# Input loads of a macaron block spread over the queues of SyncE and ScalarE

## What was changed

SyncE keeps the even weight chunks, w_qkv and the rotary table. ScalarE issues x, the odd weight chunks and w_o at the head of its program, ahead of its first activation. No other engine's program is changed, and the transfers have the same size.

```diff
@@ scalar
+            e.dma_start(x[:], hidden).then_inc(x_in, 16)
+            for c in range(1, NCHUNK, 2):
+                e.dma_start(chunk_in(c), chunk_source(c)).then_inc(w_in[c], 16)
+            e.dma_start(wo[:], w_o).then_inc(wo_in, 16)
             magnitudes(0)
             magnitudes(1)
@@ sync
-            for c in range(NCHUNK):
-                src = w_fc[c] if c < NPAIR else w_proj[c - NPAIR]
-                e.dma_start(chunk_in(c), src).then_inc(w_in[c], 16)
-                if c == 0:
-                    e.dma_start(x[:], hidden).then_inc(x_in, 16)
+            for c in range(0, NCHUNK, 2):
+                e.dma_start(chunk_in(c), chunk_source(c)).then_inc(w_in[c], 16)
             e.dma_start(wqkv[:], w_qkv).then_inc(wqkv_in, 16)
             e.dma_start(rope_sb[:], rope).then_inc(rope_in, 16)
-            e.dma_start(wo[:], w_o).then_inc(wo_in, 16)
```

More of the change, by code:

```diff
@@ L175, in chunk_in, with chunk_source @@
             return wproj[:, 2 * (c - NPAIR):2 * (c - NPAIR) + 2, :]
+        def chunk_source(c):
+            return w_fc[c] if c < NPAIR else w_proj[c - NPAIR]
         def chunk_out(c):
```

## What the kernel has to compute

```python
def _ternary_weight(w, group_size):        # group_size 64
    wb = w.astype(bfloat16); wg = wb.reshape(-1, group_size)
    scale = clip(mean(abs(wg), axis=-1, keepdims=True), 1e-08, None)
    q = clip(round(wg / scale), -1.0, 1.0)
    return (q * scale).reshape(w.shape)

def ffn(x, W_fc, W_proj):                  # 256 -> 1024 -> 256
    h = square(relu(x @ ternary(W_fc).T))
    return rms_norm(h) @ ternary(W_proj).T

x = x + 0.5 * ffn(layernorm(x), W_fc, W_proj)
x = x + attention(layernorm(x), Wq, Wk, Wv, Wo)   # 16 heads of 16, 4 kv heads, rotary
x = x + 0.5 * ffn(layernorm(x), W_fc, W_proj)
```

## Where the time went without the edit

| | before |
|---|---|
| time, median of 3 runs | 73.94 us (73.87 to 80.33) |
| profiled execution: its time / span of the slowest core | 73.89 us / 72.0 us |
| spans of the 8 cores | 70.8 to 72.0 us |
| mean granted PE clock of the 8 cores | 0.953 to 1.000 |
| busy share PE / VectorE / ScalarE / GpSimd | 87% / 66% / 63% / 26% |
| input queue (q1): packets, MB, share of 16 engines' span | 2016, 3.29 MB, 16.4% |
| PE clock in 40 slices of the span | 9999755589999... (tenths; 9 to the end) |
| DMA busy in 40 slices | 18979982000... (tenths; 4 in the last) |

### Profiler output for the unedited kernel

The page is one execution under the profiler, slowest core; times in us unless marked ns, Lnnn a source line. Parts: engine busy times, 40 slices in busy tenths (PEclk is TensorE's granted clock), DMA queues, the critical chain, the costliest instruction groups (busy, mean ns, idle before and its releaser), DMA issues.

```text
span 72.0 us, 1673 instructions; the slowest of 8 cores (70.8 to 72.0 us)
## 1 busy us (share of the span) xinstructions
PE 62.9 (87%) x664; PEld 50.0 (69%) x664; DVE 47.5 (66%) x119; ACT 45.4 (63%) x92; POOL 18.6 (26%) x27
## 2 busy tenths in 40 slices
PE   1983497999999998978999999999999799999940
PEld 0320423988899897956879959868667699999930
DVE  4979759999989858288499643929005060888550
ACT  5161979479999923778989865766831417995000
POOL 5902406477443630305249200000000000000210
PEclk9999755589999999999999999999999999999999
DMA  1897998200000000000000000000000000000004
GB/s 7 271 132 246 322 344 263 99 0 9 0 0 0 0 14 0 0 0 5 0 0 0 0 0 9 0 0 0 0 0 0 9 0 0 0 0 9 0 1 145
DMA packets 2023, 3.39 MB, mean 47 GB/s; under 512 B 352, under 2 KB 608, under 8 KB 2016
## 3 DMA queue, kind: packets, MB, share of 16 engines
q1 hardware_dynamic: 2016, 3.29, 16.4%
HBM read 3.03 MB, written 0.26 MB: 46 GB/s over the span
## 4 chain that ended last, share of the span: by engine, by line
PE 61%; ACT 16%; DVE 14%; DMA 4%; issue 2%; DVEq 0%
PE ps L263 8%; PE ps L275 7%; PE ps L415 6%; PE ps L434 6%; PE ps L391 5%; PE ps L406 5%; DMA wfc<-w_fc 4%; ACT u L555 4%; ACT uh L557 3%; ACT r L553 3%; PE ps L340 3%; PE ps L465 3%; PE ps L370 3%; PE ps L480 2%; ACT prob L542 2%; DVE ul L740 2%
## 5 line engine op out<-in xcount | busy, mean ns | idle before, releaser
L891 POOL TENSOR_TENSOR w<-prob,w_signed 128x512 fp32r<-128x512 bf16 x8 | 9.3, 1161 | 11.9 <-DVE prob L722 11.9
L836 DVE TENSOR_REDUCE nmax<-ps 128x2 fp32r<-128x512 f32 x16 | 10.1, 683 | 2.4 <-PE ps L391 2.4
L622 ACT ACTIVATE prob<-ps 128x512 f32<-128x512 f32 x16 | 9.0, 598 | 2.9 <-PE ps L415 2.9
L896 POOL TENSOR_TENSOR gain<-ms,neg_half 128x2 f32<-128x2 f32 x2 | 1.4, 714 | 28.8 <-DVE on_diag L750 28.8
L275 PE MATMUL ps<-w,uh 128*128 128x256 f32 x32 | 8.4, 301 | 0.2 <-DVE ul L740 0.2
L263 PE MATMUL ps<-xh,w 128*128 128x256 f32 x32 | 8.4, 346 | 0.0
L218 PE MATMUL ps<-filler 128*128 128x512 bf16 x16 | 6.5, 536 | 1.4 <-DVE filler L764 1.4
L275 PE MATMUL ps<-w,ul 128*128 128x256 f32 x32 | 7.7, 278 | 0.0
L553 ACT ACTIVATE r<-ps 128x512 f32<-128x512 f32 x8 | 4.7, 592 | 3.6 <-PE ps L263 3.3
L263 PE MATMUL ps<-xl,w 128*128 128x256 f32 x32 | 6.8, 296 | 0.0
L740 DVE TENSOR_TENSOR ul<-u,uh 128x512 fp32r<-128x512 f32 x8 | 6.3, 786 | 0.7 <-ACT uh L557 0.3
(11 more groups left out here) (100 smaller groups left out, 129.0 us busy)
## 6 DMA issues: line engine op xcount, KB each, us to landing
wfc<-w_fc SPq DMA_DIRECT2D x4, 256.0 KB, 5.6
wproj<-w_proj SPq DMA_DIRECT2D x4, 256.0 KB, 7.2
wqkv<-w_qkv SPq DMA_DIRECT2D x1, 384.0 KB, 8.4
x<-hidden SPq DMA_DIRECT2D x1, 256.0 KB, 3.3
wo<-w_o SPq DMA_DIRECT2D x1, 256.0 KB, 7.4
y<-x SPq DMA_DIRECT2D x2, 128.0 KB, 1.8
rope_sb<-rope SPq DMA_DIRECT2D x1, 16.0 KB, 7.7
```

The costliest lines, as they stand in the source:

```text
L622: e.activation(prob[:, :, w, :], halves(ps[:, ST_BANK[w % NST], :]), ACT.Exp, scale=HD ** -0.5).then_inc(a["exp_done"], 1)
L836: e.tensor_reduce(nmax[:, hp, t, :], halves(ps[:, MAX_BANK[m % NMAX], :]), AX.X, ALU.max, negate=True).then_inc(a["max_done"], 1)
L891: e.tensor_tensor(chunk_out(c), halves(w_mark[:, c, :]), halves(w_signed[:, c, :]), ALU.mult).then_inc(tern_done, 1)
```

## Forecast, written ahead of the run

The prediction took one chain, begun when ScalarE can start chunk 0, to bound the kernel; a start 1.0 to 1.6 us later, middle 1.3, with nothing behind shortened, gave 73.94 + 1.3 = 75.2 us, range 74.2 to 76.2.

## On the chip

Slower: a run takes 3.6% more time than it did.

| | before | after |
|---|---|---|
| time, median of 4 runs | 73.92 us (73.87 to 80.33) | 76.53 us (76.45 to 76.75) |
| ratio, 95% interval | | 1.0364 [1.0322, 1.0405]: slower |
| profiled execution: its time / span of the slowest core | 73.89 / 72.0 us | 76.75 / 74.9 us |
| spans of the 8 cores | 70.8 to 72.0 us | 72.3 to 74.9 us |
| input queues: MB, share of 16 engines' span | 3.29 MB, 16.4% | 1.72 MB, 9.0% and 1.57 MB, 6.7% |

The execution of 80.33 us is a slow one; the ratio compares fast executions alone.

A forecast was written before the change was run, and what follows sets the result against it.

The forecast's parts named there:

- the right chain: Kernel start: chunk 0 lands, ScalarE takes magnitudes at 3.83 us, then PE and VectorE alternate without a gap to first hidden matmuls.
- the right sign: Whole kernel: the change makes it later, 73.94 + 1.3 = 75.2 us; faster was given 0.07, slower 0.40.
- a loss within 2%: Whole kernel: a time up to the 2% bound of 75.42 us, close to the forecast's middle; chance 0.53.
- the start of the first magnitudes sets everything behind it: ScalarE at the start: magnitudes of chunk 0 start 1.0 to 1.6 us later, middle 1.3, and the chain hands on nearly all.
- ScalarE's own load: ScalarE's head: six issues fill about 2.8 to 3.4 us, the table load adds 1.28; free at 4.8 to 5.4 us.
- whichever side of the issues it stood: ScalarE's head: the 1.28 us table load adds to the six issues whether put ahead of or behind them.
- chunk 0 should land at 4.0 to 4.6 us, hidden behind the issues: First weight chunk: sharing DMA engines with x, then chunk 1, it lands then instead of 3.80 us, while ScalarE still issues.
- later chunks don't matter: Chunks behind chunk 0: landing earlier buys nothing; chunk 3 perhaps 0.7 us later, inside the shift of the start.
- move with the chain: PE at the start: it idles longer before early group sums, but its half-speed stretch was assumed only to shift with the chain.

## Looking back

### Why the prediction was wrong

The prediction had the right chain and the right sign, but gave 75.2 us (74.2 to 76.2), with a loss within 2% as the likeliest; measured were 76.53 us, 3.64% slower.

**The main cause.** The first weight chunk lands late because x is issued on a second queue at the same moment and is in flight beside it. With x alone moved to ScalarE's queue, everything else as before, the kernel took 76.54 us (ratio 1.0393 [1.0312, 1.0474] to the kernel before), the whole loss. On that kernel's slowest core ScalarE was free at 2.43 us and waited for the chunk until 6.57. On the slowest core of the changed kernel the first magnitudes start at 6.46 us instead of 3.83, and these 2.63 us are nearly all of the 2.9 us by which the span grew.

**Right: the start of the first magnitudes sets everything behind it.** The magnitudes of chunk 0 were to start later and the chain was to hand that on. From slowest core to slowest core it hands 2.63 us on and adds 0.20 us up to the first ReLU and 0.07 us behind it. Keeping ScalarE busy until 5.15 us with idle work and no change to any transfer took 75.36 us (1.0186 [1.0114, 1.0259]), 1.34 us more, for a start 1.3 us later than on the slowest core of before.

**Right in mechanism, a little low in size: ScalarE's own load.** Six issues and the table load behind them were to free ScalarE at 4.8 to 5.4 us. They did so at 4.97 to 5.19 us on five cores and at 5.59 to 6.02 on three; on the latest core the issues alone ran to 4.70 us. Had this bound decided near 5.15 us on every core, the predicted 75.2 us would have been close, as the 75.36 us with ScalarE kept busy show. One detail was wrong: the table load was to add its 1.28 us whichever side of the issues it stood. Put ahead of them it ran from 0.72 to 2.00 us and the first issue began at 1.43, so that ScalarE was through at 4.70 us on the slowest core of that kernel.

**The step that failed: "chunk 0 should land at 4.0 to 4.6 us, hidden behind the issues".** On four cores it did land early, at 3.89 to 4.04 us. On the other four it landed at 5.37, 5.76, 6.22 and 6.43 us, and on the slowest core ScalarE, free at 5.19 us, idled 1.27 us for it. I had priced sharing as a small delay, the same on every core, and read it on one core, while the time is that of the worst of eight. With x alone on the second queue, where ScalarE hides nothing, the magnitudes start at 4.20 to 6.57 us over the cores, a scatter of 2.4 us where before it was 0.65.

How chunk 0 is late, the traces show in part. The four late cores moved 89 to 117 GB/s from 1.5 to 3 us, the other four 173 to 206, and with one queue all eight 137 to 231. On the slowest core 13 of the chunk's 16 completions came at 4.13 to 4.52 us, as the prediction had the whole chunk, and the last three at 6.38 to 6.43; on the other late cores twelve came by 4.71 us and the last four at 5.19 to 6.22. Between lies the stretch of 4.5 to 6 us, in which the slowest core moved 81 GB/s; but two of the late cores moved over 200 in it, so that the stretch alone doesn't explain the wait. Why two queues start slowly on some cores, and why three or four parts of the chunk fall behind, was not tried.

Two more runs bear on this. With x still on ScalarE's queue but issued 0.7 us later, chunk 0 landed as early as ever (magnitudes at 3.40 to 4.04 us on all cores) and the time fell to 75.06 us; the rest of the loss is x itself, which then landed as late as 8.26 us and held up the layer norm. With both in one queue, x first, the time was 75.61 us (1.0145 [1.0039, 1.0251]). Coming second (and being issued 0.43 us later with it) costs a part; running side by side costs the rest. An even split of bytes doesn't explain it: on the slowest core of the changed kernel chunk 0's own queue had moved 302 KB by 4.5 us, more than the chunk's 256, and the queue of x 232 KB, yet chunk 0 wasn't complete, so parts of later transfers had got ahead of its last parts. What lets that happen with two queues more than with one stays open.

The Trainium skill, page "DMA: Bandwidth & Descriptors", section "Queues, rings and completion order", says that each DMA engine takes turns between the queues that have work for it, a packet at a time. The trace fits that: packets of both queues move in the same quarters of a microsecond from 2.8 us on, and chunk 0, first in its queue, took 5.70 us with a second queue at work and 3.07 us without. The same page, section "Issuing engines are not separate DMA queues", says that transfers started on several engines interleave on the same 16 DMA engines and that only issue time is saved; here SyncE's last issue moved from 6.81 to 3.32 us, and no work behind it gained.

**Half right: later chunks don't matter.** Earlier chunks were to buy nothing and later ones to cost nothing. In the changed kernel the second chunk's magnitudes start at 8.11 us on the slowest core, and nobody on its chain waits for them. But with the table load put ahead of the six issues, which cured chunk 0 (magnitudes at 4.67 to 5.51 us on all cores), one core got its second chunk only at 11.47 us and the kernel stayed at a ratio of 1.0342 [1.0241, 1.0444]. So a transfer other than the first can become the late one too.

**PE's clock, assumed to "move with the chain".** From slowest core to slowest core it did: 11.04 us from first magnitudes to first ReLU before, on core 1, and 11.24 after, on core 6. Over all cores the mean of that stretch rose from 9.95 to 10.55 us, and core 6 itself had 10.27 before. PE's idle time in front of the first group sum had grown from 0.32 to 2.96 us on the slowest core, and the five fillers behind that sum took 2.34 us instead of 1.24:

```profile
4.51 0.41 PE L227 MATMUL ps<-prob,group_ones 128*128 128x512 bf16 x1 [0.32 <-ACT prob L542]
4.76 1.24 PE L218 MATMUL ps<-filler 128*128 128x512 bf16 x5
```

```profile
7.14 0.61 PE L230 MATMUL ps<-prob,group_ones 128*128 128x512 bf16 x1 [2.96 <-ACT prob L545]
7.54 2.34 PE L221 MATMUL ps<-filler 128*128 128x512 bf16 x5
```

The first fence is the PE timeline of the kernel before, the second that of the changed one, each on its slowest core. The fillers are off the chain; the first group sum, on it, held the chain for 0.62 us instead of 0.43, which is the 0.20 us between the two slowest cores. Against the same core before, or against the mean, the longer stretch is 0.97 or 0.60 us, so PE's part in the loss is open between 0.20 and 0.97 us. Three more fillers ahead of the first group sum brought the mean back to 9.89 us in one execution, but gave no gain in time that could be measured (1.0422 [1.0308, 1.0537]).

### What to carry to other kernels

Before loads are spread over a second queue, ask which single transfer the first link of the chain waits for, and keep it alone at the head: here one 256 KB transfer put beside it, at the same moment, cost 2.5 us of 74, while it bought nothing that anyone waited for. Price shared transfers on all cores and against the core's rate over time, not by an equal split of an average rate: with eight cores the latest landing decides. And count what issues cost on an engine with work of its own: six of them and a table load left ScalarE free at 5 to 6 us, where it had been free at 2.

### What the runs showed of the hardware

- All 8 cores have a stretch from 4.5 to 6 us in which they move 41 to 131 GB/s (kernel before) although inputs are queued; the rates around it are 160 to 371 and 187 to 322 GB/s. It is not always that deep: with x alone on ScalarE's queue the same stretch has 115 to 302 GB/s. What makes it wasn't tried.
- Two transfers of 256 KB issued within 0.02 us on two queues: chunk 0's magnitudes could start at 4.20 us on one core and 6.57 us on another of the same execution. In one queue, first in line, the scatter was 3.46 to 4.11 us.
- A transfer's 16 completions can be far apart: on the slowest core of the changed kernel chunk 0's first 13 came at 4.13 to 4.52 us and its last three at 6.38 to 6.43 us, where in the kernel before all 16 came at 3.16 to 3.80 us.
- DMA issues on ScalarE don't wait for a table load ahead of them: with the load at 0.72 to 2.00 us, x was issued at 1.43 us, as soon as the wait in front of it, for the filler tile, was over. With the issues ahead, the load began only after the last one (3.91 us). The Trainium skill, page "ScalarE: Activation LUTs", section "What ACT_TABLE_LOAD costs", gives 1283 ns for the load; the traces agree (1.28 us in every kernel).
- The recorded PE clock can miss half speed. On the slowest core of the changed kernel the granted clock is 1.00 over the whole span, and yet five 512-column fillers took 2.34 us at 7.54 us, where they took 1.24 us in the kernel before. Back to back, fillers came every 0.43 us in the slow case, which is 512 columns at the 1.2 GHz level, and every 0.22 us in the fast one. The Trainium skill, page "TensorE: Matmul & The Clock Gate", section "Seeing it yourself", warns that the recorded clock events are unreliable; this trace is a case of it, and here the durations told more.
